# Attention's first two items are loaded during the projections, and the first item's context maxima are computed there

## What was changed

Item 1 gets key and query tiles of its own (`KX`, `QX`), which lie where `XR` is later. Both first items are loaded during the projections: item 0 in batches 1 and 2, item 1 in batches 3 to 5. Their rows of ones and zeros are filled by GpSimd and not loaded. The 32 context maxima of item 0 are spread over the outputs of batches 3 to 7 (4, 7, 7, 7, 7), through a PSUM tile `R` of two banks, for which the accumulators go from six to four. The transposition and the shift rows of item 0 follow at the end of the projections. The loops over batches are unrolled from batch 3 on for PE and DVE, and for ACT but for batch 6. Attention begins with the first scores of item 0, with item 0's self maxima behind them; its buffers are laid out in another order, and item 2 is the first that it loads.

```diff
 NKE = NK + NK % 2
+XC = 402
+XOFF = [0, 400, 800, TC - XC]
+XTILES = [(p, q, c) for p in range(2) for q in range(QT) for c in range(4)]
+FILLED = 18
...
 class First:
-    def __init__(self, r_):
+    def __init__(self, r_, KX, QX):
+        self.KX, self.QX = KX, QX
         self.K, self.Q = r_.sb("K0", [P, 2, NKE], F32R), r_.sb("Q0", [P, 2, 2, T], F32R)
         self.vraw = r_.sb("vraw0", [P, NKT, GC])
         self.zero = r_.sb("zero", [64 - KROWS, 2, 2, T])
         self.part, self.mx = r_.sb("part", [P, 2, 2, QT, 4]), r_.sb("mx", [P, 2, 2, 2, QT])
-        self.s_ld, self.s_vld, self.s_fill = r_.sem("ld0"), r_.sem("vld0"), r_.sem("fill0")
+        self.sh = r_.sb("sh1", [G * QT, 2, P], F32R)
+        self.s_ld, self.s_vld, self.s_fill = [r_.sem(f"ld{n}") for n in range(2)], r_.sem("vld0"), r_.sem("fill0")
+        self.s_max, self.s_took, self.s_shd = r_.sem("max0"), r_.sem("took0"), r_.sem("shd1")
         self.s_wr = {n: r_.sem("wr_" + n) for n in WRITES}
-    def clear(self, pool):
-        pool.memset(self.zero[:, :, :, :], 0.0).then_inc(self.s_fill, 1)
-        for h in range(2):
-            pool.wait_ge(self.s_fill, h + 1)
-            pool.memset(self.K[64 * h + 32:64 * h + 64, :, :].bitcast(F32), 1.0).then_inc(self.s_fill, 1)
-        pool.wait_ge(self.s_fill, 3)
-    def load_zeros(self, eng):
-        eng.wait_ge(self.s_fill, 3)
-        for n in WRITES:
-            eng.wait_ge(self.s_wr[n], written(n, 1))
-        for h in range(2):
-            eng.dma_start(self.Q[64 * h + KROWS:64 * h + 64, :, :, :].bitcast(F32), self.zero[:, :, :, :]).then_inc(self.s_ld, 16)
-    def load_rows(self, eng, h, r, QS, KS):
+    def keys(self, n):
+        return (self.K[:, :, :], self.Q[:, :, :, :]) if n == 0 else (self.KX[:, :, :], self.QX[:, :, :, :])
+    def fill(self, pool, n):
+        done = 5 * n
+        K, Q = self.keys(n)
+        if n == 0:
+            pool.memset(self.zero[:, :, :, :], 0.0).then_inc(self.s_fill, 1)
+            done = 1
+        for t, v in ((K, 1.0), (Q, 0.0)):
+            for h in range(2):
+                pool.wait_ge(self.s_fill, done)
+                pool.memset(t[64 * h + 32:64 * h + 64].bitcast(F32), v).then_inc(self.s_fill, 1)
+                done += 1
+        pool.wait_ge(self.s_fill, done)
+    def load_rows(self, eng, n, h, r, QS, KS):
+        K, Q = self.keys(n)
         rows = slice(64 * h + r * D, 64 * h + (r + 1) * D)
-        eng.dma_start(self.K[rows, :, 0:NK].bitcast(F32),
-                      KS[KPART[r]].rearrange("(i p h d) c -> i h d p c", i=NI, p=2, h=2)[0, h]).then_inc(self.s_ld, 16)
+        if h == 0 and r == 0:
+            for w in WRITES[:-1]:
+                eng.wait_ge(self.s_wr[w], written(w, 1))
+        if r == 2:
+            eng.wait_ge(self.s_fill, 4 * n + 5)
+        eng.dma_start(K[rows, :, 0:NK].bitcast(F32),
+                      KS[KPART[r]].rearrange("(i p h d) c -> i h d p c", i=NI, p=2, h=2)[n, h]).then_inc(self.s_ld[n], 16)
         q = QS[QPART[r]].rearrange("(i p h d) (k c) -> i h k d p c", i=NI, p=2, h=2, k=2)
         for kind in range(2):
-            eng.dma_start(self.Q[rows, kind].bitcast(F32), q[0, h, kind]).then_inc(self.s_ld, 16)
+            eng.dma_start(Q[rows, kind].bitcast(F32), q[n, h, kind]).then_inc(self.s_ld[n], 16)
     def load_values(self, eng, VS):
+        eng.wait_ge(self.s_wr["v"], written("v", 1))
         eng.dma_start(self.vraw[:, :, :], VS[0]).then_inc(self.s_vld, 16)
+    def max_tile(self, pe, m, buf):
+        p, q, c = XTILES[m]
+        if m == 0:
+            pe.wait_ge(self.s_ld[0], 16 * FILLED)
+        else:
+            pe.wait_ge(self.s_took, m)
+        for h in range(2):
+            half = slice(64 * h, 64 * h + 64)
+            ins = pe.matmul(buf[:, h, 0:XC], self.Q[half, 1, p, q * P:(q + 1) * P],
+                            self.K[half, p, T + XOFF[c]:T + XOFF[c] + XC], start=True, stop=True)
+        ins.then_inc(self.s_max, 1)
+    def take(self, dve, m, buf):
+        p, q, c = XTILES[m]
+        dve.wait_ge(self.s_max, m + 1)
+        dve.tensor_reduce(self.part[:, :, p, q, c], buf[:, :, 0:XC], AX.X, ALU.max).then_inc(self.s_took, 1)
+        if m == len(XTILES) - 1:
+            dve.wait_ge(self.s_took, m + 1)
+            dve.tensor_reduce(self.mx[:, 1].rearrange("p h r q -> p (h r q)"),
+                              self.part[:, :, :, :, :].rearrange("p h r q c -> p (h r q) c"), AX.X, ALU.max
+                              ).then_inc(self.s_took, 1)
+    def turn(self, pe, idf, buf):
+        n = len(XTILES) + 1
+        pe.wait_ge(self.s_took, n)
+        pe.transpose(buf[0:G * QT, 0, 0:P], self.mx[:, 1].rearrange("p h r q -> p (h r q)"), idf[:, :]).then_inc(self.s_max, 1)
+    def shift_parts(self, dve, buf):
+        n, t = len(XTILES) + 1, buf[0:G * QT, 0, 0:P]
+        dve.wait_ge(self.s_max, n)
+        dve.tensor_scalar(self.sh[:, 0], t, -1.0, None, ALU.mult).then_inc(self.s_took, 1)
+        dve.wait_ge(self.s_took, n + 1)
+        dve.scalar_tensor_tensor(self.sh[:, 1], t, -1.0, self.sh[:, 0].bitcast(F32), ALU.mult, ALU.subtract
+                                 ).then_inc(self.s_took, 1)
+    def shift_rows(self, eng):
+        eng.wait_ge(self.s_took, len(XTILES) + 3)
+        for h in range(2):
+            for r in range(2):
+                row = 64 * h + KROWS + r
+                eng.dma_start(self.Q[row:row + 1, 1].bitcast(F32), self.sh[2 * QT * h:2 * QT * (h + 1), r].bitcast(F32)
+                              ).then_inc(self.s_shd, 16)
...
-        NBANK = 6
+        NBANK = 4
         acc = [r_.ps(f"acc{i}", [P, T]) for i in range(NBANK)]
         tps = [r_.ps(f"tps{c}", [P, T]) for c in range(KC)]
+        R = r_.ps("R", [P, 2, T])
+        BM = 3
+        took = [0, 4, 11, 18, 25, 32]
+        def tiles_of(b):
+            if b < BM:
+                return {}
+            ms = list(range(took[b - BM], took[b - BM + 1]))
+            first_k = 10 if b == BM else 0
+            ks = [first_k + 2 + i * (NO - 4 - first_k) // len(ms) for i in range(len(ms))]
+            return dict(zip(ks, ms))
...
-                first.clear(pool)
+                first.fill(pool, 0)
                 const.masks(pool)
                 for n in range(1, B):
                     power(n)
+                    if n == 2:
+                        pool.wait_ge(s_rstd, n + 2)
+                        first.fill(pool, 1)
             @block.vector
             def _(dve):
...
-                def body(b, more):
+                def body(b, more, tiles={}):
                     for k, o in enumerate(outs):
                         bank = acc[k % NBANK]
+                        if k in tiles:
+                            first.take(dve, tiles[k], R)
...
-                with dve.Fori(0, B - 1) as b:
+                with dve.Fori(0, BM) as b:
                     body(b, True)
-                body(B - 1, False)
+                for b in range(BM, B):
+                    body(b, b + 1 < B, tiles_of(b))
+                first.shift_parts(dve, R)
...
-                def body(b, more, early=None):
+                def body(b, more, early={}):
                     seen = set()
                     for k, o in enumerate(outs):
                         if k == NSELF and more:
                             x_high(b + 1)
                         if k not in rank:
                             continue
-                        if early == 0 and k == 0:
-                            first.load_zeros(act)
-                        if early is not None and rank[k] in (2, 6, 10):
-                            first.load_rows(act, early, rank[k] // 4, QS, KS)
+                        if rank[k] in early:
+                            first.load_rows(act, *early[rank[k]], QS, KS)
...
-                with act.Fori(0, B - 2) as b:
-                    body(b, True)
-                body(B - 2, True, 0)
-                body(B - 1, False, 1)
+                body(0, True)
+                body(1, True, {7: (0, 0, 0), 10: (0, 0, 1), 13: (0, 0, 2)})
+                body(2, True, {2: (0, 1, 0), 6: (0, 1, 1), 10: (0, 1, 2)})
                 first.load_values(act, VS)
                 const.gates(act)
+                body(3, True, {2: (1, 0, 0), 8: (1, 0, 1)})
+                body(4, True, {2: (1, 0, 2), 8: (1, 1, 0)})
+                body(5, True, {2: (1, 1, 1), 8: (1, 1, 2)})
+                with act.Fori(6, B - 1) as b:
+                    body(b, True)
+                body(B - 1, False)
+                first.shift_rows(act)
...
-                def body(b, more):
+                def body(b, more, tiles={}):
                     for k, o in enumerate(outs):
+                        if k in tiles:
+                            first.max_tile(pe, tiles[k], R)
                         if k == NSELF and more:
...
-                with pe.Fori(0, B - 1) as b:
+                with pe.Fori(0, BM) as b:
                     body(b, True)
-                body(B - 1, False)
```

(84 more changed lines are left out.)

## The computation

```python
x = x + tanh(g_xattn[0]) * xattn(layernorm(x), ctx)
x = x + tanh(g_ffn[0]) * ffn(layernorm(x))

def xattn(x, c):                       # x (8, 512, 256), c (8, 1601, 128)
    q, k, v = heads(x @ Wq + bq), heads(x @ Wk + bk), heads(x @ Wv + bv)
    y = softmax(causal(q @ k.T * scale)) @ v
    qc, kc, vc = heads(x @ Wcq + bcq), heads(c @ Wck + bck), heads(c @ Wcv + bcv)
    y = y + softmax(qc @ kc.T * scale) @ vc
    return y @ Wp + bp
```

## Baseline

| what | value |
|---|---|
| time, median of 3 | 2587.22 us (2585.43 to 2588.54) |
| profiled execution, time | 2587.05 us |
| its span | 2585.3 us |
| PE / DVE / ACT / POOL busy, share of the span | 94 / 75 / 61 / 18 % |
| issues of the eight value stores (`v_items<-pj_vbuf`), one at the end of each batch | 49.3, 70.4, 95.8, 122.5, 149.7, 175.6, 203.7, 239.5 us |
| what the load of one item's rows moves | 6 x 264.1 KB of keys, 12 x 64.0 KB of queries, 2 x 128.0 KB of zeros |
| longest waits of DVE for a value store in the projections | 17.2 us, the last one |

### Profiler output for the unedited kernel

How to read it: one execution, slowest core, us unless ns; L and a number is a source line. 1 busy time by engine, 2 the same in 40 slices (tenths; PEclk the granted TensorE clock), 3 DMA queues, 4 the chain that set the end, 5 groups by cost and what they waited for, 6 DMA issues and landing times. The chain is left out here.

```text
span 2585.3 us, 55085 instructions
## 1 busy us (share of the span) xinstructions
PE 2433.1 (94%) x20198; PEld 1473.8 (57%) x20198; DVE 1926.2 (75%) x3186; ACT 1575.7 (61%) x3360; POOL 464.0 (18%) x534
## 2 busy tenths in 40 slices
PE   6886999999999999999999999989899999999996
PEld 6775444444444444444444444448788887888885
DVE  7866888888888888888888888836653555655647
ACT  4441577777777777777777777774334543443542
POOL 2002110101001010100101001011423314404514
PEclk9997799999999999999999999998799999999998
DMA  7999675664746656475665747234224422422633
GB/s 250 406 368 310 90 105 88 85 100 67 92 80 88 93 75 98 69 92 78 90 90 70 104 65 91 40 92 162 80 80 137 142 89 80 141 66 84 184 103 106
DMA packets 163395, 305.67 MB, mean 118 GB/s; under 512 B 44071, under 2 KB 110766, under 8 KB 154798
## 3 DMA queue, kind: packets, MB, share of 16 engines
q1 hardware_dynamic: 149790, 265.52, 49.4%
q0 software_dynamic: 12288, 33.57, 4.2%
q10 hardware_dynamic: 1072, 3.23, 0.4%
HBM read 165.10 MB, written 127.68 MB: 113 GB/s over the span
## 5 line engine op out<-in xcount | busy, mean ns | idle before, releaser
L817 ACT ACTIVATE at_P<-at_ST 128x512 f32<-128x512 f32 (+4 forms) x2176 | 1095.6, 559 | 369.6 <-PE at_ST L860 347.1
L768 DVE TENSOR_REDUCE f_part<-at_R 128x2 f32<-128x804 f32 x1024 | 975.8, 993 | 118.7 <-PE at_R L848 113.1
L875 PE MATMUL at_OP<-at_P,at_V 128*32 128x256 f32 x8192 | 643.1, 385 | 16.1 <-ACT at_O L825 12.9
L860 PE MATMUL at_ST<-at_Q,at_K 64*128 64x512 f32 (+4 forms) x1428 | 343.8, 455 | 3.7 <-ACT at_P L817 3.7
L875 PEld LDWEIGHTS at_OP<-at_P,at_V 128*32 128x32 f32 x8192 | 163.3, 108 | 265.2 <-ACT at_P L817 184.4
L751 POOL TENSOR_SCALAR_AFFINE_SELECT at_P<-at_P 128x512 f32<-128x512 f32 x128 | 81.2, 635 | 1090.2 <-ACT at_P L817 1090.2
L848 PE MATMUL at_R<-at_K,at_Q 64*128 64x402 f32 x1344 | 271.1, 392 | 5.1 <-DVE f_part L768 5.1
L860 PEld LDWEIGHTS at_ST<-at_Q,at_K 64*128 64x128 f32 (+1 forms) x1428 | 141.5, 180 | 218.7 <-ACT at_P L817 203.3
L765 DVE TENSOR_REDUCE f_mx<-at_R 128x2 f32<-128x256 f32 (+3 forms) x256 | 209.8, 820 | 43.0 <-PE at_R L841 40.9
L1842 DVE TENSOR_TENSOR ex_ab<-ex_bank,ex_sg 128x256 f32<-128x256 f32 x148 | 62.7, 424 | 195.8 <-ACT ex_sg L1925 178.1
L848 PEld LDWEIGHTS at_R<-at_K,at_Q 64*128 64x128 f32 x1344 | 127.8, 185 | 115.8 <-issue 69.1
(11 more groups left out here) (246 smaller groups left out, 4143.5 us busy)
## 6 DMA issues: line engine op xcount, KB each, us to landing
at_K<-k_parts SPq DMA_DIRECT2D x126, 264.1 KB, 10.5
k_parts<-pj_kpart SPq DMA_DIRECT2D x32, 800.5 KB, 9.5
expert_rows<-ex_rb SPq DMA_DIRECT2D x148, 128.0 KB
ex_xb<-sorted SPq DMA_DIRECT2D x72, 256.0 KB, 3.3
v_items<-pj_vbuf SPq DMA_DIRECT2D x8, 2176.0 KB, 14.9
q_parts<-pj_qpart SPq DMA_DIRECT2D x32, 512.0 KB, 12.1
at_Q<-q_parts SPq DMA_DIRECT2D x252, 64.0 KB, 10.6
f_K<-k_parts SPq DMA_DIRECT2D x60, 264.1 KB, 10.1
```

The source lines that it names most:

```text
L768: dve.tensor_reduce(part[:, :, p, q, c], buf[:, :, 0:XC], AX.X, ALU.max).then_inc(s_drain, 1)
L817: act.activation(Pt[(NKT * n + s) % NP][0:rows, h, c0:T], ST[(NST * n + s * G + h) % NB][0:rows, c0:T], ACT.Exp, scale=SCALE).then_inc(s_e ...
L860: pe.matmul(ST[t % NB][0:rows, c0:T], K[n % NU][half, p, keys], Q[n % NU][half, kind, p, c0:T], start=True, stop=True).then_inc(s_st, 1)
L875: ins = pe.matmul(OP[32 * h:32 * h + 2 * D, at], V[n % 2][0:rows, key_tile(s), h, :], Pt[(NKT * n + s) % NP][0:rows, h, at], start=s in (0 ...
```

## Expected

DVE was taken to set the time twice where the change acts, with DMA engines 0.99 busy in the projections. 26 us saved behind them against 12 to 13 us lost in them gave 13 us net: 2574 us, 2561 to 2587.

## Timing with the edit

About level: a run takes 0.28% more time than it did.

The changed kernel took 2594.31 us (median of 12 runs, 2591.48 to 2598.09) against 2586.92 us (12 runs) for the kernel before, measured beside it. The ratio is 1.0028, with a 95% interval of 1.0019 to 1.0037: slower by 7.4 us, where 13 us faster was forecast.

The account below looks back on a forecast made before the run.

Parts of the forecast that it names:

- saved behind the projections: Start of attention: 31.7 us removed, about 7.9 us returned, about 2 us of waits gone; net 26 us saved.
- the second one: In the projections: added loads and DVE maxima make them end 12 to 13 us later, near 252 us.
- item 1's load: In the projections: 2.35 MB less 0.26 MB of zeros at 385 GB/s on DMA engines 0.99 busy, 5.5 us.
- the shift parts: Behind the projections: everything between 239.5 us and their end at 271.2 leaves the path, 31.7 us.
- the eight self maxima: Start of attention: now behind the first scores, no longer beside the shift rows' landing, so they return about 7.9 us.
- The maxima: Projections: 0.9 us each on DVE, 6.3 us per batch of seven; five batches stretch 2 to 3 us each, loads included.
- The four accumulators: Projections: four instead of six, counted as part of the 12 us by which five batches stretch, loads included.
- What the end of the projections gives back: Last batch: its long 17.2 us wait shrinks, as no loads collide there, and gives back part.
- The way to the other side: Projections: DVE cannot absorb the maxima, five batches grow 6 us each, 30 us more, 2591 us; slower given 0.09.

## Looking back

### Why the prediction was wrong

The forecast was 2574 us, faster by 13: 26 us saved behind the projections, 12 to 13 lost in them. Measured were 23.1 us saved and 30.4 us lost, hence 7.4 us slower (2594.31 us). The step that failed is the second one, the price of the work that was moved into the projections. The main cause of the outcome is that these costs were not absorbed as forecast: item 1's load and the first item's 32 maxima together were put at 12 us and cost 25.0 us. With the fill out of DVE's way, the last value store stood at 265.0 us with both and at 240.0 us with neither (and six accumulators). GpSimd's fill of item 1's tiles, which was left out of the sum, cost 4.9 us more. DMA traffic and DVE each had less room than the forecast gave them, and where the one was relieved the other set the pace.

- **What is saved behind the projections.** The forecast took away the maxima and the shift parts (31.7 us), put the eight self maxima back (7.9 us) and allowed 2 us for waits. This mechanism was right. From the last value store to the shift rows of item 1 it took 76.6 us before and 53.5 us after, so 23.1 us for the forecast 26. The self maxima now hold ACT up, and the second four exponentials start 8.7 us after the first.
- **Item 1's load.** The term was bytes over the rate of the stage, less the zeros no longer loaded: 5.5 us. With the maxima left out, the last value store stood at 252.5 us with that load in the projections and at 240.0 us without it, 12.5 us, of which 9.5 us arose after its first transfer was issued. The DMA engines were taken for 8.0 us by it, and the traffic beside it went 3% slower. With the maxima kept, the same load cost only 4.2 us (265.0 against 260.8 us), for then DVE, with PE close beside it, set the pace of the last four batches, and DMA did not.
- **The maxima.** The forecast saw that 19 us of DVE work and 6.3 us more fill a batch of 26 us, and still expected only 2 to 3 us for each of five batches with the loads in it, some 7 us for maxima and accumulators in all. Leaving the maxima out with the four accumulators kept brought the last value store from 265.0 to 251.2 us (with six accumulators to 252.5). With item 1's load out of the projections they cost 20.8 us (260.8 against 240.0 us), out of 29 us that they took alone between the stages. So between a quarter and a little over half of their time disappeared into waits.
- **The four accumulators.** They were counted among the costs. None is seen: without maxima, four gave 251.2 us and six 252.5 us, which is within what two executions differ by. Whether four cost something beside the maxima, no run tells.
- **The fill.** It was left out of the forecast. GpSimd's four memsets stretched DVE's normalisation in batch 1 from 1.4 to 10.6 us. With the fill started only when the normalisation was done, the projections ended 4.9 us sooner and the kernel took 2587.14 us, level with the one before. The same fill put alone into the kernel before cost it 3.7 us (2589.62 against 2585.97 us). This could have been read from the kernel before, whose first normalisation stood beside the memsets at the start and took 9.65 us. Its DVE line and GpSimd's:

```profile
9.79 9.65 DVE L351 TENSOR_SCALAR pj_xn<-pj_xin,pj_st,pj_rstd 128x256 f32<-128x256 f32 x4 [0.93 <-POOL pj_rstd L317]
```

```profile
11.54 7.36 POOL L171 MEMSET f_K<- 32x4228 f32 x2
```

- **What the end of the projections gives back.** The forecast was that the last batch loses its 17.2 us wait. It went from 35.8 to 26.2 us, as said, but the load of item 0 costs in the early batches what it no longer costs in 6 and 7. With that load moved and neither item 1's load nor the maxima in the projections, batches 4 to 7 took 17.3 us less than before and batches 1 to 3 took 17.2 us more; the last value store stood at 240.0 us against 239.5. No net gain came from there.
- **The way to the other side.** It was named: DVE, in order and full, cannot absorb the maxima, each of five batches grows by 6 us, 2591 us. The mechanism held for four of the five batches: with item 1's load out of the projections, the maxima stretched batches 4 to 7 from 99.7 to 117.0 us, 4.3 us each, with DVE busy 104 us of the 117. That the sum came near the measured time is in part luck, for it had neither the fill nor the loads in it, and against the kernel before, whose last batches carried item 0's load, batches 4 to 7 did not grow (115.7 against 117.0 us); the whole loss stands in batches 1 to 3 (104.9 against 73.2 us).

DVE's normalisation beside the fill agrees with what the Trainium skill states (SBUF — State Buffer, Who interferes with whom): a `tensor_scalar` can need the port pair that VectorE shares with GpSimd, and whichever holds it blocks the other for a whole instruction. In the trace each of the four operations lasted 2.0 to 3.8 us, one for each memset, and 0.41 us without one.

What stays open: no run loads items 0 and 1 with larger packets, and why the load's packets are slow was not tested. Nor do the runs tell whether DVE's reductions or PE's matmuls make the maxima dear; DVE was busy 71 of 80 us there and PE 70. The ends of the projections are from one profiled execution each. In batch 1 ACT's issue of item 0's first load took 4.5 us, and DVE waited 4.2 us for ACT behind it; with the later fill these were 5.2 and 6.4 us. Batch 1 took 31.5 us with the later fill against 21.1 us before, so this may be dear, but it was not isolated.

### What to carry to other kernels

Before work is moved into an earlier stage, ask what bounds that stage, and ask again with the work in it. Here DMA set the pace without the maxima, and DVE (with PE close beside it) with them, so a load cost 9 to 12 us in the one case and 4 in the other, and bytes over rate (5.5 us) foretold neither. A DMA share near 1.0 does not settle it: it was 1.01 and 0.99 in the two. Who waits for whom does: DVE for the stores, or the stores for DVE. Idle time of an engine that waits for stores is free only in part, since filling it takes away the slack by which it catches up. Look for GpSimd memsets beside DVE's `TENSOR_SCALAR` from SBUF to SBUF, and start them behind it; and when an item starts earlier, check what the next item needs, for here the early start without the early load of item 1 made the kernel 10 us slower than with it.

### What the runs showed of the hardware

A GpSimd memset of 3.7 us over 32 partitions held up a DVE `TENSOR_SCALAR` of 0.41 us from SBUF to SBUF for its whole length (3.8 us for the longest), one operation for each memset (10.6 us for four beside two of 3.7 and two of 1.9 us). DVE operations that read PSUM were not held up by the same memsets (1.41 us for two and 1.42 us for four, as elsewhere). A loss of 9.2 us in batch 1 of the kernel before shrank to 3.8 us at the end of its projections.

The queue with the row loads (264 KB and 64 KB each, into 16 partitions) and one value load moved its bytes at 234 GB/s of the time that its packets took on the DMA engines, the queue with the stores and inputs at 372 to 383 GB/s, in a stretch whose share of busy engines was 1.02. A DMA share of 0.99 went with 349 GB/s where DVE was busy 71 of 80 us, and one of 1.01 with 378 GB/s where it was busy 55.
